# Two graph layers and two expert layers on one core: the passes beyond the plan and their preparation go into a second branch

## What was changed

It makes one program into two at the end of each expert layer. Every engine reads `n` ahead of the last planned pass. With `n` = 0 the first branch returns that pass at once; otherwise the second lists the further passes, loads, splits and gathers for the first of them, runs them, and returns the last. The last planned pass therefore gathers, splits and builds nothing for a successor, and the two passes at the end build no slots for one. `find_more` stays in pass 1 (now at step 2) and counts `n` itself. The lists of splits are written out: in the first layer one a step as before, without the four at the end; in the second layer they lie elsewhere, four fewer. Matrices 4 and 3 are loaded in the scatter of the first graph layer (behind `v_psum`, some 54 us into the span), in the place of `qkvo` weights that are no longer needed, and matrix 1 behind matrix 2 after the first expert layer. `finish` is the old return as a function, in both branches.

```diff
         def further(eng, x, n, body):
-            with eng.If(n > 0):
-                with eng.Fori(0, MORE // 2) as i:
+            with eng.Fori(0, MORE // 2) as i:
...
-                lead = [AHEAD] * self.base if f == 0 else [3, 8, 3, 8, 3, 8, 5, 5, AHEAD]
...
+                if f == 0:
+                    split = [1] * (self.chunks - ahead) + [0] * ahead
+                else:
+                    wide = [2, 2, 2, 2, 2, 1, 1, 1]
+                    split = [0, 0, 0, 1, 1, 0, 1, 1, 1, 2, 2, 2, 2, 2, 1, 1, 0, 1, 0, 1, 0, 1, 0, 1] + wide + \
+                            [0, 0, 1, 0, 1, 0, 1, 0] + wide + [0, 1, 0, 1, 0, 1, 0, 1] + [1, 1, 0, 1, 1, 0, 1, 1] + \
+                            [1, 1, 1, 1, 1, 1, 0, 0]
...
# SP
+                with sp.If(n < 1):
+                    sp.wait_ge(x.y_free, x.base)
+                    reload()
+                    if f == 0:
+                        next_matrices(x.chunks)
+                with sp.Else():
...
-            for c in range(J):
+            for c in range(AHEAD):
+                load_chunk(ex[0], 0, 0, c)
+            sp.wait_ge(v_psum, T)
+            load_matrix(4)
+            load_matrix(3)
+            for c in range(AHEAD, J):
                 load_chunk(ex[0], 0, 0, c)
...
             for e in range(1, ex[0].base):
-                if e in (2, 4, 6):
-                    load_matrix({2: 4, 4: 3, 6: 1}[e])
                 load_pass(ex[0], e)
...
# ACT
-                if j == 4:
+                if j == 4 and not x.final(e):
                     gathered_hi(x, e + 1, 1 - par)
...
                 for e in range(x.base):
+                    if x.final(e):
+                        n = count_more(f, act)
...
+                with act.If(n < 1):
+                    finish(x.base - 1)
+                with act.Else():
+                    act.wait_ge(more_ready[f], 1)
+                    for c in range(AHEAD):
+                        weight_hi_more(x, x.base, c)
+                    gathered_hi(x, x.base, x.base % 2)
+                    further(act, x, n, body)
+                    finish(n + (x.base - 1))
...
# DVE
+                ch.link(V.tensor_reduce(list_f[:, 0:1], over[0:1, :, :].rearrange("p m e -> p (m e)"), AX_X, ALU.add))
+                V.tensor_copy(list_i[f][:, 16:17], list_f[:, 0:1]).then_inc(list_ready, 1)
...
-                if j == 4:
+                if j == 4 and not x.final(e):
                     gathered_lo(x, e + 1, 1 - par)
                     slots_of(x, e + 1)
-                if j == 5:
+                if j == 5 and not (x.planned(e) and e > x.base - 3):
                     to_slots(x, e + 2)
...
-                        if e == 1 and j < 5:
-                            (find_more, list_codes, list_experts, list_places, list_shares)[j](f)
-                        if e == x.base - 1 and j == 0:
-                            list_biases(f)
+                        if e == 1 and j == 2:
+                            find_more(f)
...
+                with dve.If(n < 1):
+                    finish(x.base - 1)
+                with dve.Else():
+                    list_codes(f)
...
# PE
             def turn_out(x, p):
-                pe.wait_ge(x.xghi, 2 * p + 6)
+                if x.planned(p) and x.final(p + 1):
+                    pe.wait_ge(x.y_act, p)
+                    pe.wait_ge(x.y_dve, x.tails(p - 1))
...
-                if j == 3:
+                if j == 3 and not x.final(e):
                     gather(x, e + 1)
...
+                with pe.If(n < 1):
+                    finish(x.base - 1)
+                with pe.Else():
+                    banks_read()
+                    gather(x, x.base)
+                    further(pe, x, n, body)
+                    finish(n + (x.base - 1))
```

More of the change, by code:

```diff
@@ L653, in body, with reload, next_matrices @@
                         load_more(x, e + 1, v, c)
[L655 to L658 removed]
+                def reload():
+                    rows = x_dram[f][1:N + 1, :].rearrange("(t p) d -> p t d", p=P)
+                    for t in range(T):
+                        sp.dma_start(x_sb[:, t, :], rows[:, t, :]).then_inc(x_in[t], 16)
+                def next_matrices(m):
+                    sp.wait_ge(x.whi, m)
+                    sp.wait_ge(x.wlo, m)
+                    sp.wait_ge(back_hi_ready, 1)
+                    load_matrix(2)
+                    load_matrix(1)
+                with sp.If(n < 1):
[4 more added lines that the diff above has]
+                with sp.Else():
+                    sp.wait_ge(more_ready[f], 1)
+                    w = sp.value_load(list_i[f][0:1, 8:9], min_val=0, max_val=NE - 1)
+                    for c in range(AHEAD):
+                        load_more(x, x.base, w, c)
+                    further(sp, x, n, body)
+                    last = n + (x.base - 1)
+                    sp.wait_ge(x.y_free, last + 1)
+                    reload()
+                    if f == 0:
+                        next_matrices(last * J + (J + AHEAD))
+            for c in range(AHEAD):
[4 more added lines that the diff above has]
+            for c in range(AHEAD, J):
                 load_chunk(ex[0], 0, 0, c)
@@ L687, in _ @@
                 load_pass(ex[1], e)
-            last = more_experts(1)
-            sp.wait_ge(ex[1].y_free, last + 1)
-            rows = x_dram[1][1:N + 1, :].rearrange("(t p) d -> p t d", p=P)
-            for t in range(T):
-                sp.dma_start(x_sb[:, t, :], rows[:, t, :]).then_inc(x_in[t], 16)
+            more_experts(1)
             for t in range(T):
@@ L1159, in weights_lo @@
                 for g in x.splits[e * J + j]:
-                    weight_lo(x, x.base, g if g < x.chunks else (g - x.chunks,))
+                    weight_lo(x, e, g)
             def qkvo_lo_part(m):
@@ new lines, in banks_read, with finish @@
+                def banks_read():
+                    pe.wait_ge(x.y_act, x.base - 1)
+                    pe.wait_ge(x.y_dve, x.tails(x.base - 2))
+                def finish(last):
+                    for j in range(J - LAG, J):
+                        out_of_hidden(x, last, j)
+                    if x.final(last):
+                        banks_read()
+                    else:
+                        pe.wait_ge(x.xghi, last * 2 + 4)
+                    turn_last(x, last)
+                    pe.wait_ge(back_hot_ready, 2 * f + 2)
+                    for part, (y, ready) in enumerate(((back_hi, back_hi_ready), (back_lo, back_lo_ready))):
+                        if part == 0:
+                            for s, m in enumerate((P, TAIL)):
+                                pe.wait_ge(ready, 2 * f + s + 1)
+                                for t in range(T):
+                                    MM(pb[t][:, :], back_hot[s][0:m, t * P:(t + 1) * P], y[0:m, s, :], start=s == 0,
+                                       stop=False, skip_group_check=True)
+                        else:
+                            pe.wait_ge(ready, 2 * f + 2)
+                            for t in range(T):
+                                for s, m in enumerate((P, TAIL)):
+                                    last = MM(pb[t][:, :], back_hot[s][0:m, t * P:(t + 1) * P], y[0:m, s, :], start=False,
+                                              stop=s == 1, skip_group_check=True)
+                                last.then_inc(back_psum, 1)
```

216 lines of the change are left out of this document (94 added, 122 removed).

## The program it belongs to

```python
x = x + gnn0(layernorm(x), edges)     # attention within 32 groups of 16 nodes, edge bias
x = x + ffn0(layernorm(x))            # 8 experts, top 2: (up + 1) * quick_gelu(gate), then down
x = x + gnn1(layernorm(x), edges)     # Chebyshev series of order 5 over the graph, and a linear layer
x = x + ffn1(layernorm(x))            # 8 experts, top 2: gelu(W1), then W2
```

## Where the time went without the edit

| | |
|---|---|
| runs | 704.00, 704.17, 704.88 us (median 704.17) |
| the profiled execution | 706.59 us, of which the span of the trace is 704.8 us |
| busy: PE, DVE, ACT, POOL | 628.8, 545.3, 349.2, 115.7 us |
| mean granted clock of PE | 0.946 |
| stages (us of the span) | first graph layer and router 0 to 194, first expert layer 194 to 391, Chebyshev stage 391 to 505, second router 505 to 525, second expert layer 525 to 705 |

### One profiled run, no edit

How to read it: one execution, slowest core, us unless ns; L and a number is a source line. 1 busy time by engine, 2 the same in 40 slices (tenths; PEclk the granted TensorE clock), 3 DMA queues, 4 the chain that set the end, 5 groups by cost and what they waited for, 6 DMA issues and landing times.

```text
span 704.8 us, 20321 instructions
## 1 busy us (share of the span) xinstructions
PE 628.8 (89%) x7793; PEld 481.4 (68%) x7793; DVE 545.3 (77%) x1273; ACT 349.2 (50%) x632; POOL 115.7 (16%) x207
## 2 busy tenths in 40 slices
PE   6999999987798888889796999999979798989966
PEld 3648999954598877889693444444448697988962
DVE  6789999677899997979982795237677958788962
ACT  3542000043576777878664342112057668788851
POOL 2000000002330442232510100000014012131510
PEclk9999999999999999999995899999978899999985
DMA  9700111102188899899844810000037858788733
GB/s 299 292 2 3 48 48 47 47 3 90 46 275 324 283 332 328 322 347 300 275 138 123 342 60 1 0 1 1 0 132 273 267 177 290 226 270 304 226 99 121
DMA packets 35626, 119.16 MB, mean 169 GB/s; under 512 B 5160, under 2 KB 5752, under 8 KB 35392
## 3 DMA queue, kind: packets, MB, share of 16 engines
q1 hardware_dynamic: 30768, 112.44, 44.8%
q0 software_dynamic: 2400, 4.05, 3.8%
q10 hardware_dynamic: 2352, 1.23, 0.7%
HBM read 109.47 MB, written 8.24 MB: 167 GB/s over the span
## 4 chain that ended last, share of the span: by engine, by line
PE 55%; DVE 22%; DMA 7%; issue 7%; ACT 6%; POOL 1%; POOLq 0%; SPq 0%; ACTq 0%; DVEq 0%
DVE r_split L1151 10%; PE pb L1810 9%; PE pb L1812 9%; PE pb L1811 9%; PE pb L1940 8%; DMA r_stage<-in_chunks 7%; PE pb L2078 3%; ACT r_split L852 3%; PE pb L2111 2%; PE pb L1933 2%; PE pb L2113 2%; PE pb L2112 2%; PE pb L1934 2%; DVE r_work L1636 2%; PE pb L2128 1%
## 5 line engine op out<-in xcount | busy, mean ns | idle before, releaser
L1151 DVE SCALAR_TENSOR_TENSOR r_split<-r_stage,r_split 128x1024 f16<-128x1024 f32 (+1 forms) x144 | 210.2, 1469 | 33.5 <-ACT r_split L852 25.8
L852 ACT ACTIVATE r_split<-r_stage 128x1024 f16<-128x1024 f32 (+1 forms) x136 | 169.0, 1256 | 33.2 <-DMA r_stage<-in_chunks 19.2
L1810 PE MATMUL pb<-r_work,r_split 128*128 128x144 f16 (+9 forms) x800 | 144.9, 224 | 20.5 <-DVE r_work L1649 12.4
L1812 PE MATMUL pb<-r_work,r_split 128*128 128x144 f16 (+9 forms) x800 | 145.2, 225 | 0.0
L1811 PE MATMUL pb<-r_work,r_split 128*128 128x144 f16 (+9 forms) x800 | 145.1, 225 | 0.0
L2111 PE MATMUL pb<-r_work,r_split 128*128 128x64 f16 (+9 forms) x544 | 102.2, 228 | 21.7 <-DVE r_work L1599 12.7
L2112 PE MATMUL pb<-r_work,r_split 128*128 128x64 f16 (+9 forms) x544 | 102.5, 228 | 0.7 <-issue 0.7
L2113 PE MATMUL pb<-r_work,r_split 128*128 128x64 f16 (+9 forms) x544 | 102.5, 228 | 0.0
L1810 PEld LDWEIGHTS pb<-r_work,r_split 128*128 128x128 f16 x800 | 78.7, 99 | 27.5 <-issue 14.7
L1940 PE MATMUL pb<-r_work 128*128 128x256 f16 x512 | 84.4, 273 | 0.0
L1933 PE MATMUL pb<-r_work 128*128 128x64 f16 x512 | 83.9, 193 | 0.0
(11 more groups left out here) (321 smaller groups left out, 1202.3 us busy)
## 6 DMA issues: line engine op xcount, KB each, us to landing
r_stage<-in_chunks SPq DMA_DIRECT2D x68, 768.0 KB, 5.6
r_stage<-in_chunks SPq DMA_DIRECT2D x76, 512.0 KB, 5.5
x_dram<-x_sb SPq DMA_DIRECT2D x12, 256.0 KB, 2.7
r_gnn<-in_cheb_lin SPq DMA_DIRECT2D x3, 1024.0 KB, 8.2
r_split<-in_cheb_lin SPq DMA_DIRECT2D x3, 1024.0 KB, 13.7
x_sb<-x_dram SPq DMA_DIRECT2D x8, 256.0 KB, 3.7
x_sb<-in_x SPq DMA_DIRECT2D x4, 256.0 KB, 3.5
r_split<-in_Wq SPq DMA_DIRECT2D x1, 1024.0 KB, 8.0
```

Source lines behind the costliest of these rows:

```text
L852: nc.scalar.activation(x.hi(g), x.stage(g), ACT.Copy, scale=W_SCALE).then_inc(x.whi, 1)
L1151: V.scalar_tensor_tensor(x.lo(g), x.stage(g), W_SCALE, x.hi(g), ALU.mult, ALU.subtract)\
L1810: MM(o, sh, mh, start=start, stop=False)
L1812: return MM(o, sl, mh, start=False, stop=stop)
```

## On the chip

Change in run time: -4.3%.

| | before | after |
|---|---|---|
| runs beside each other | 704.00, 704.17, 704.88, 710.22 us | 671.47, 672.03, 677.13, 680.19 us |
| median | 704.52 us | 674.58 us |
| ratio of the runs, 95% interval | | 0.9566 [0.9479, 0.9654] |
| span of the profiled execution | 704.8 us | 669.4 us |
| mean granted clock of PE | 0.946 | 0.984 |

The change is faster by 4.3%, inside the range and 8 us short of the forecast in the median. The runs of after lie 8.7 us apart, more than the forecast is off. The profiled one, 671.47, is the fastest of them.

A forecast was written before the change was run, and what follows sets the result against it. No single engine was taken to set the end (PE 55% of the chain, DVE 22%, a waited-on DMA 7%), so each stage was read by itself. Terms summed to -37.6, from 704.2 to 666.6 us; range 656 to 681.

The forecast's parts named there:

- 1. list, first layer: Pass 1, first expert layer: moving the list off DVE shortens it to 21.7 us, -3.1, bounds 0 and -4.4.
- 2. matrices: passes 3, 5: First expert layer: without matrix loads ahead of their chunks, passes 3 and 5 take 21.4 us each, -4.2 in all.
- 2. scatter: Matrices 4 and 3 landing in the scatter cost +0.5 us, bounds 0 to +6; over 1 us longer would mean wrong.
- 3. last pass, first layer: PE's wait for the bias product and the gather go; the pass takes 21.6 us, -6.6.
- 4. return, first layer, to the Chebyshev products: PE falls through at the first branch; return 9.7 us (-8.2), +0.7 for the jump before `keep_busy`: -7.5.
- 5. passes 0 and 1, second layer: Pass 1 falls to 22.6 us, -4.8, and pass 0 splits later, -0.2; bounds -2.6 and -5.7.
- 6. passes 7 and 8, second layer: Gather and bias waits go, last pass 15.6 us, -3.7; two splits fewer in pass 7, -0.3.
- 7. return, second layer: Without PE's 3.32 at the branch and at a faster clock, the return takes 15.9 us: -7.7.
- PE pays at the entry: Rival, 0.17: the branch still costs PE 3.6 us, now entering the first branch, and the clock falls; 678.3 us.
- passes 1 to 6 don't shorten: Rival, 0.13: loads and splits together set the pace, so the list and matrix gains fall to 0; 673.9 us.
- the last, slower by code on every engine: Rival, 0.03: unfetched code stalls PE, ACT and DVE at 12 places, 3.6 us each, 43.2 in all; 709.8 us.
- my third rival: Rival, 0.09: DVE's jump at the end of `finish` takes 3.6 us, making 1.9 late in each layer; 670.4 us.

The follow-up runs named there:

- run 3: The changed kernel with the list of further passes made in pass 1 again in both layers, biases still in the second branch: 685.88 us.
- run 5: The changed kernel with matrices 4 and 3 loaded ahead of passes 2 and 4 of the first layer again, not in the scatter: 675.86 us.
- run 4: The changed kernel with the list in pass 1 and the further passes' biases at step 0 of the last pass again: 691.46 us.
- runs 6 to 9: Changed kernel with, in turn: PE's branches swapped, 682.99 us; DVE's swapped, 678.47; matrices 2 and 1 loaded after x landed, 675.54; ACT's bias loads behind transposes, 674.13.
- run 1: The changed kernel with the second layer's splits in the order of before, still ending at 72 chunks: 676.73 us, 0.9582 of before.
- run 2: The changed kernel with narrow passes 2, 4 and 6 of the second layer splitting at their start again: 668.89 and 675.39 us.
- run 6: The changed kernel with PE's two branches swapped, further passes first and the return in the else part: 682.99 us, 0.967 of before.
- Runs 6 and 7: The changed kernel with the further passes' branch first and the return in the else part: on PE alone 682.99 us, on DVE alone 678.47 us.
- run 12: The changed kernel run again without an edit, beside two kernels with combined edits on one chip: 677.37 us, 0.9595 of before.

## Looking back

### Why the prediction was right, and where it was off

Measured terms are differences of the profiled spans, by the tables above; the last column says which run shows the cause.

| step | forecast | measured | |
|---|---|---|---|
| 1. list, first layer | -3.1 | -3.6 | run 3: 3.7 |
| 2. matrices: passes 3, 5 | -4.2 | -5.5 | run 5: 3.3 for one |
| 2. scatter | +0.5 | +1.2 | PE's wait for code; run 5 |
| from the scatter to pass 0 | 0 | -1.1 | none |
| passes 0, 2, 4, 6, first layer | 0 | -1.1 | pass 6 alone -1.0 |
| 3. last pass, first layer | -6.6 | -6.8 | run 4: biases 4.0 |
| 4. return, first layer, to the Chebyshev products | -7.5 | -4.6 | runs 6 to 9 |
| Chebyshev stage to pass 0 | 0 | -0.4 | |
| 5. passes 0 and 1, second layer | -5.0 | -7.3 | run 3: list 3.9; run 1: order 3.9 |
| passes 2 to 6, second layer | 0 | +4.1 | run 2: order |
| 6. passes 7 and 8, second layer | -4.0 | -1.2 | run 2: order 1.6 in pass 7; a split on ACT in pass 8 |
| 7. return, second layer | -7.7 | -9.1 | run 6 |
| sum | -37.6 | -35.4 | |

Parts 1, 2, 3 and 7 came out by their own working, within 1.5 us each. The entry of PE's first branch falls through (79 ns; run 6 shows what it would cost otherwise), and with it the clock of the returns came back, 0.98 and 0.95. The rivals "PE pays at the entry" and "passes 1 to 6 don't shorten" are out, and the last, slower by code on every engine, fell with the result.

*Two terms that came out partly by luck.* The scatter is 1.2 us longer, and I had named more than 1 us there as a sign of being wrong. Over the twelve profiles with these loads it is 0.8 longer on the mean, so the +0.5 was about right, though not its reason, that two loads alone meet no chunks: they met PE's code. Pass 0 starts at 186.72 for 186.66 all the same (the 194 of the stage table is too late), because the stage behind the scatter was shorter; it takes 41.9 to 44.0 us in the fourteen profiles, without an edit there. And the second return of the profiled run, 14.6 us from DVE's branch, is the shortest of eleven with that order of branches: the others have 15.6 to 17.3, 16.4 on the mean, which would be -7.3 for the -7.7 of part 7. What ends it is what part 7 said, x: in seven of the eleven the last addition starts as its quarter of x lands (665.22 and 665.20 here).

*Mis-sized: part 4.* The first addition was to come 9.7 us behind the last step and came 12.2 behind it (-5.7 for -8.2), and the jump ahead of `keep_busy` cost 1.1 for 0.7 (what is left of the -4.6). I had made x the next thing to be late. Its first quarter landed at 358.95, long before; it was DVE's jump over the second branch, my third rival, to which I gave 0.09 and 1.9 us in each layer. It happened in the first layer, where the addition came 4.0 us later behind the branch than in the second; the 9.7 had held some 1.5 of that, for x. In the second layer DVE waits for PE anyway (1.38 us, by a semaphore). What led me wrong was the earlier trace rows: DVE's branch of 63 to 69 ns looked cheap, and is the decision only. The Trainium skill, page "Advanced Engine Details and Errata", section "Control Flow Timing", gives some 108 ns for a compare-and-branch. At the returns the rows show 47 to 85 ns where nothing is jumped over or the engine is DVE, so that DVE's 63 to 69 agreed with it only loosely; PE's 3.6 to 8.7 us and DVE's unnamed stall are what a jump costs. The Trainium skill, page "Runtime: NRT & Kernel Launch", section "Instruction fetch mechanics", has the stall on a target outside the fetched code. Runs 6 and 7 agree: the stall goes where the jump goes (3.6 us, and 2.28). The code blocks shown behind run 12 say the same.

*Mis-sized: the order of the splits.* I gave it -0.2 and -0.3 in parts 5 and 6 and nothing in passes 2 to 6. It is worth -3.9 in passes 0 and 1 (run 1) and +5.2 in passes 2 to 7 (run 2; run 1, which splits otherwise in pass 7 too, gets back 2.9). The list, which was to bring 4.8 in part 5, brought 3.9 (run 3). Two effects of the order that I had not priced nearly cancel, and the sum held as well as it did for that reason too.

*Mis-sized: the last pass of the second layer.* It was to take 15.6 us and takes 16.7, with its six splits put beside PE's matmuls. One of them stands in PE's way, longer than the 1.5 us that I had allowed any wait:

```profile
641.62 0.23 PE L1847 MATMUL pb<-r_work,r_split 128*128 128x160 f16 x1 [1.92 <-ACT r_split L865]
```

*The rest of the 8 us.* Between the profiled executions the gain is 706.59 - 671.47 = 35.1, and the sum of 37.6 misses it by 2.5. Another 5.2 are that the profiled execution before stood 2.1 above its median and that after 3.1 below its own; 0.3 is the median of before, 704.52 here and 704.17 in the forecast. All ten executions of the changed kernel, 671.47 to 680.19, lie above the 666.6: its direction and its range held, but the forecast itself was too low. The changed kernel has waits of about 2 us behind which the clock falls in some runs (pass 6 above, 2.2 us) and not in others.

### What to carry to other kernels

Cost a branch by what the engine does behind it, not by the branch's row alone (PE's row holds the jump, DVE's does not): look for idle time that ends by "issue" on every engine, and put the common case where nothing is jumped over ahead of work that others wait for. A list of when buffers are freed is an order of loads; when it is rewritten, cost every pass it touches, not the ones it was meant for. And compare all stretches of the two traces before explaining any.

### What the runs showed of the hardware that I had not expected

A jump costs each engine its own price: ACT went on 0.1 us behind its own (its next activation starts at 358.35, its last of the return ends at 358.25), DVE stood for up to 7.5 us (run 1), and PE's branch took 3.6 us at the entry of a return and 7.1 to 8.7 at its end, beside the loads of the next stage. With two loads of 256 KB moved behind the transposes the latter was 4.3, 7.7 and 6.6. The 16 KB of code themselves move in about 1 us; the rest is the time until they start, 0.9 to 1.2 us with no other load moving and up to 6.3 beside the loads of the next stage. Loads can make straight code late as well: 2 MB issued ahead of the scatter cost PE 0.7 to 1.2 us in eight profiles of twelve.
